# Causal mask of the second score pass: a matmul with the identity into PSUM in place of affine selects on GpSimd

**Trace summary.** The page is one execution under the profiler, slowest core; times in us unless marked ns, Lnnn a source line. Parts: engine busy times, 40 slices in busy tenths (PEclk is TensorE's granted clock), DMA queues, the critical chain, the costliest instruction groups (busy, mean ns, idle before and its releaser), DMA issues. The chain is left out here.

```text
span 1353.6 us, 32803 instructions
## 1 busy us (share of the span) xinstructions
PE 988.4 (73%) x9667; PEld 777.6 (57%) x9761; DVE 889.2 (66%) x2082; ACT 697.4 (52%) x1684; POOL 813.7 (60%) x958
## 2 busy tenths in 40 slices
PE   3557778767788777877878878876518999999800
PEld 2335656656566555665656656654317888888700
DVE  5565788887899878988788987885434222222176
ACT  2234455444455544645545554554227666666567
POOL 6444467766677666776667766665514555555565
PEclk9688898898899989999888988988759999999955
DMA  1576556765567655676556765572165222222165
GB/s 65 126 151 142 110 130 144 147 153 126 118 144 165 155 121 118 157 151 147 129 118 143 166 146 129 114 172 61 35 177 132 79 72 71 71 70 66 43 197 176
DMA packets 157656, 167.10 MB, mean 123 GB/s; under 512 B 13312, under 2 KB 109840, under 8 KB 157552
## 3 DMA queue, kind: packets, MB, share of 16 engines
q1 hardware_dynamic: 146448, 144.78, 47.4%
q0 software_dynamic: 8640, 17.97, 3.9%
q10 hardware_dynamic: 2464, 3.18, 0.8%
HBM read 95.14 MB, written 66.26 MB: 119 GB/s over the span
## 5 line engine op out<-in xcount | busy, mean ns | idle before, releaser
L553 ACT ACTIVATE p<-ps_exp 128x512 f32<-128x512 f32 x384 | 227.8, 598 | 344.4 <-PE ps_exp L1003 193.9
L685 DVE TENSOR_REDUCE row_max<-ps_max 128x2 f32<-128x512 f32 x256 | 174.4, 682 | 158.6 <-PE ps_max L982 133.4
L1301 POOL DMA_INDIRECT y_dram<-ys,xs x142 | 137.3, 967 | 153.6 <-DVE ys L1466 127.7
L401 POOL TENSOR_TENSOR rope_sum<-rope_cos,rope_sin 128x512 f32<-128x512 f32 x128 | 162.4, 1269 | 91.7 <-DVE rope_sin L729 90.1
L416 POOL TENSOR_SCALAR_AFFINE_SELECT p<-p 128x512 f32<-128x512 f32 x256 | 171.8, 695 | 67.4 <-ACT p L553 66.9
L980 PE MATMUL ps_max<-k_stack,q_stack 120*128 120x256 f16 x512 | 109.3, 298 | 125.2 <-DMA k_stack<-scratch 120.2
L450 POOL DMA_INDIRECT xs_dram<-x,row_no x128 | 129.3, 1010 | 32.5 <-issue 31.0
L1539 PE MATMUL ps_y<-w_sb,hid 128*128 x1136 | 144.3, 280 | 0.4 <-DMA w_sb<-w 0.4
L1455 DVE TENSOR_TENSOR xs_split<-xs,xs_split 128x256 f16<-128x256 f32 x71 | 30.2, 425 | 166.6 <-ACT xs_split L1340 166.6
L1539 PEld LDWEIGHTS ps_y<-w_sb,hid 128*128 128x128 f32 x1136 | 132.1, 192 | 3.9 <-issue 0.6
L980 PEld LDWEIGHTS ps_max<-k_stack,q_stack 120*128 120x128 f16 x512 | 47.0, 109 | 146.6 <-DMA k_stack<-scratch 61.1
(11 more groups left out here) (190 smaller groups left out, 2400.3 us busy)
## 6 DMA issues: line engine op xcount, KB each, us to landing
scratch<-parts SPq DMA_DIRECT2D x64, 640.0 KB, 9.9
k_stack<-scratch SPq DMA_DIRECT2D x32, 512.0 KB
q_stack<-scratch SPq DMA_DIRECT2D x32, 512.0 KB
xs<-xs_dram SPq DMA_DIRECT2D x71, 132.0 KB, 2.2
q_stack<-scratch SPq DMA_DIRECT2D x32, 256.0 KB
k_stack<-scratch SPq DMA_DIRECT2D x32, 256.0 KB
y<-y_dram SPq DMA_DIRECT2D x32, 256.0 KB, 3.3
x_in<-x SPq DMA_DIRECT2D x32, 128.0 KB, 9.6
```

Of the source, the lines that this page charges most:

```text
L401: g.tensor_tensor(rope_sum[:, s], rope_cos[:, s], rope_sin[:, s], ALU.add).then_inc(sum_done, 1)
L553: a.activation(dst, ps_exp[:, u % 2], ACT.Exp, scale=SCALE).then_inc(exp_done, 1)
L685: v.tensor_reduce(row_max[:, 1, h:h + 2], ps_max[:, u % 2].rearrange("p (h t) -> p h t", h=2), AX.X, ALU.max).then_inc(max_done, 1)
L1301: g.indirect_dma_start(out=y_dram, out_offset=bass.IndirectOffsetOnAxis(ap=xs[:, b.slot, r, C:C + 1].bitcast(I32), axis=0), in_=ys[:, b.sl ...
```

**Old kernel.**

| what | before |
| --- | --- |
| median of 3 runs (lowest, highest) | 1366.74 us (1361.62, 1369.95) |
| span of the profiled execution | 1353.6 us |
| busy share PE, DVE, ACT, POOL | 73%, 66%, 52%, 60% |
| 304 to 440 us of the span: busy PE, DVE, ACT, POOL | 108.5, 116.3, 70.7, 94.4 of 136 us |
| same stretch: granted clock of PE, share of DMA | 0.93, 0.62 |
| products with the probabilities, L1021, x1024: idle before them in all | 10.0 us, most of it for DVE resid L750 |
| mask product of the first pass, full clock | 0.27 us on 256 columns (L982), 0.38 us on 512 (L989) |
| start of such a product to the start of the next one | 0.11 us (585.77 to 585.88), 0.22 us (590.67 to 590.89) |

**Reference program.**

```python
def attention(x, W_kv, g_kv, W_kdec, W_vdec, W_q, W_qdec, W_krope, W_qrope, W_o):   # x: 32 x 256 x 128
    kv_c = x @ W_kv                                        # rank 32
    kv_c = kv_c * rsqrt(mean(kv_c * kv_c, -1) + 1e-6) * g_kv
    q_c = x @ W_q                                          # rank 64
    k_content, v = heads(kv_c @ W_kdec, 8), heads(kv_c @ W_vdec, 8)    # 16 heads
    q_content = heads(q_c @ W_qdec, 8)
    k_rope = rope(heads(x @ W_krope, 32)); q_rope = rope(heads(q_c @ W_qrope, 32))
    q, k = concat(q_content, q_rope), concat(k_content, k_rope)        # 40 per head
    scores = einsum('bhqd,bhkd->bhqk', q, k) / sqrt(40)
    scores = where(causal, scores, -inf)
    out = einsum('bhqk,bhkd->bhqd', softmax(scores), v)
    return merge_heads(out) @ W_o

def ffn(xt):                                               # 8 experts, top 2, hidden 512
    probs = softmax(xt @ gate_w.T); top_w, top_i = top_k(probs, 2)
    top_w = top_w / (top_w.sum(-1) + 1e-9)
    out_all = einsum(gelu(einsum(xt, w1) + b1), w2) + b2
    return (take(out_all, top_i) * top_w).sum(1)

x = layernorm(x + attention(x))
x = layernorm(x + ffn(x))
```

**Modification.**

`mask` and its four calls are taken out of GpSimd's step, and the semaphore `masked` with them. A second constant `causalT` (-1e30 where the key lies behind the query, in the transposed layout) is made at the start. Each unit of `scores_exp` ends with one more product, `identb` x `causalT`, accumulated into the same PSUM bank over its diagonal blocks: 256 columns for 8 of the 12 units, 512 for the other 4. The exponential then gives zero there. `pv` waits for the exponentials instead of the masks.

```diff
+        causalT = sb("causalT", [P, 4, P], BF16)
...
+                made(g.memset(causalT[:, :, :], 0.0))
...
+                made(g.affine_select(out=causalT[:, :, :], in_=causalT[:, :, :], compare_op=ALU.is_ge, fill=-1e30,
+                                     base=0, pattern=[[0, 4], [1, P]], channel_multiplier=-1))
...
-                def mask(b, a):
-                    exps, = counts(pool, UNITS * b.idx + 3 * a + 3)
-                    pool.wait_ge(consts_made, NCONSTS)
-                    wait(pool, exp_done, exps)
-                    for k, tile in enumerate((p0[:, 4 * a:4 * a + 4, 0:P], p1[:, 4 * a:4 * a + 4, :])):
-                        ins = g.affine_select(out=tile, in_=tile, compare_op=ALU.is_ge, fill=fill0, base=0,
-                                              pattern=[[0, 4], [1, P]], channel_multiplier=-1)
-                        ins.then_inc(masked, 1)
...
-                    if b := at(-1):
-                        mask(b, 2)
...
-                    if b := at(-1):
-                        mask(b, 3)
...
-                    if b := at(0):
-                        mask(b, 0)
...
-                    if b := at(0):
-                        mask(b, 1)
...
                     if r < 2:
                         for k in range(2):
                             h = 4 * grp + 2 * r + k
-                            ins = t.matmul(bank[:, k * T:(k + 1) * T], ks[:, h, 0:P], qs[:, h, :], start=True, stop=True)
+                            t.matmul(bank[:, k * T:(k + 1) * T], ks[:, h, 0:P], qs[:, h, :], start=(k == 0), stop=False,
+                                     skip_group_check=True)
+                        ins = t.matmul(bank.rearrange("p (h t) -> p h t", h=2)[:, :, 0:P], identb[:, :],
+                                       causalT[:, 0:2, :], start=False, stop=True, skip_group_check=True)
                     else:
                         for k in range(4):
                             h = 4 * grp + k
-                            ins = t.matmul(bank[:, k * P:(k + 1) * P], ks[:, h, P:T], qs[:, h, P:T], start=True, stop=True)
+                            t.matmul(bank[:, k * P:(k + 1) * P], ks[:, h, P:T], qs[:, h, P:T], start=(k == 0), stop=False,
+                                     skip_group_check=True)
+                        ins = t.matmul(bank, identb[:, :], causalT[:, :, :].rearrange("p a t -> p (a t)"),
+                                       start=False, stop=True, skip_group_check=True)
                     ins.then_inc(exp_in, 1)

                 def pv(b, half):
-                    pe.wait_ge(masked, b.idx * 8 + 4 * half + 4)
+                    pe.wait_ge(exp_done, b.idx * UNITS + 6 * half + 6)
```

More of the change, by code:

```diff
@@ L31 @@
 NWEIGHTS = 14
-NCONSTS = 20
+NCONSTS = 22
 E = 8
@@ L247, in attention @@
         exp_done = sem("exp_done")
-        masked = sem("masked")
         pv_done = sem("pv_done")
@@ L452, in scatter @@
                             in_=x1[:, b.slot, k, r], in_offset=None).then_inc(scattered[b.slot], 16)
-                fill0 = g.to_reg(0.0)
                 def step(at):
```

**Estimate beforehand.** The DMA loop, about 28 us a batch, was taken as the bound. Cost 0.3 us against 0.6 us back gave -0.3 us x 31 steps, some -9 us; removal 1 to 3 us, second constant about 1 us: 1358 us, range 1338 to 1378.

**Outcome.** New time over old: 1.0101, so slower.

| what | before | after |
| --- | --- | --- |
| median (lowest, highest), 4 runs each on one chip | 1364.18 us (1360.99, 1369.95) | 1381.42 us (1381.22, 1383.24) |
| ratio to before, 95% interval | 1 | 1.0101 (1.0057 to 1.0145) |
| span of the profiled execution | 1353.6 us | 1379.9 us |
| 304 to 440 us: busy PE, DVE, ACT, POOL | 108.5, 116.3, 70.7, 94.4 us | 106.5, 98.6, 64.5, 64.8 us |

The changed kernel is 1% slower; 1358 us (1338 to 1378) had been predicted. The medians alone are a factor of 1.0126 apart. With the selects put back (second experiment) the executions fall into two groups, four at 1375 to 1379 us (median 1377.5 us, 1.0068 of before) and six at 1391 to 1399 us, its ratio is worked out from the four and three of the six, and its profile was taken of one of the six.

The account below looks back on a forecast made before the run.

Parts of the forecast that it names:

- where the loop runs and what its parts are: Attention runs at the pace of a loop through the DMA, about 28 us a batch: 14.3, 10.6 and 3.1 us.
- the clock behind the load matters: Twelve rope products behind the load took 2.64 us after 3.38 us idle, 1.47 us after 1.25 us idle.
- The price of the product added between the load's arrival and the second maximum: Unit 8's product on TensorE, 0.22 us, double at half clock: cost about 0.3 us a step.
- the sign of the change in idle time: TensorE ahead of the stacked load: 1.1 us less idle, some steps keep full clock, 0.6 us a step back.
- the eight units of each batch that were counted: Products of units 0 to 7, about 1.1 us, come before the wait for the load and fit its 3.38 us.
- that nothing on the loop feels the selects: GpSimd's selects, 171.8 us in all, are not waited for on the loop; removing them gains only 1 to 3 us.
- The rival in the prediction: Units 8 to 10 at half clock push VectorE's chain 0.6 us a step, 1385 us; slower by over 1%: 0.20.

Follow-up runs that it names:

- second experiment: The changed kernel with the affine selects put back on GpSimd and pv's old wait for them: median 1392.77 us over ten executions, ratio to before 1.0110.

**Why the prediction was wrong.**

**The main cause.** The loop through the DMA sets the pace: stacked load, first use by TensorE, maxima, parking of q, next load. The larger part of what grew in the traces (0.55 of 0.96 us a step) is the stretch from the first use to the parking, 10.85 to 11.40 us, because TensorE is now below its full clock at the start of every such stretch, where before it had the full clock in six steps of 21. Those six took 9.1 us each but for one of 12.1, in which VectorE stood still; the other 15 took 11.35 us in the mean, close to the 11.40 us of the changed kernel. With TensorE kept busy ahead of the load by four unread float products, the changed kernel had the full clock in 18 of 21 steps, 10.05 us in this stretch, and took 1333.45 us instead of 1381.42; the kernel before with eight unread products took 1340.58 us instead of 1368.14. Over the 4 us behind three first uses of the kernel before (stretch, length, then busy us and instructions of PE, PEld, DVE, ACT and POOL, then granted clock, DMA share and GB/s):

```profile
585.54:589.54 4.00, 4.00 (x26) 3.14 (x27) 0.89 (x2) 1.11 (x2) 1.72 (x3) 0.65 0.37 121
671.63:675.63 4.00, 4.00 (x38) 3.31 (x39) 2.87 (x9) 1.97 (x4) 2.73 (x5) 1.00 0.33 110
756.07:760.07 4.00, 4.00 (x38) 3.30 (x39) 2.91 (x9) 1.96 (x4) 2.76 (x5) 1.00 0.39 131
```

and of the changed kernel, where no step is better than 0.66:

```profile
484.06:488.06 4.00, 4.00 (x20) 3.18 (x21) 0.89 (x2) 1.11 (x2) 0.00 (x0) 0.50 0.43 145
571.10:575.10 4.00, 3.98 (x23) 3.28 (x24) 0.89 (x2) 1.11 (x2) 0.00 (x0) 0.57 0.37 124
689.26:693.26 4.00, 4.00 (x20) 3.19 (x21) 0.89 (x2) 1.11 (x2) 0.00 (x0) 0.50 0.25 88
```

The idle times ahead of these six first uses are 3.38, 1.65, 1.25 and 4.27, 4.50, 5.03 us. 0.50 is the lower of TensorE's two levels, 1.2 GHz; at 1.00, 2.4 GHz, 38 products fit in the 4 us, at 0.50 only 20. The Trainium skill says in "TensorE: Matmul & The Clock Gate", section "HAM oscillation — how this bites in real kernels", that a wait for a DMA in each pass of a loop can lower the clock anew for each pass; the traces agree, with the clock below full behind 15 of 21 such waits before and behind 20 of 20 after.

**Right: where the loop runs and what its parts are.** The prediction read the DMA loop from the profile and cut it into issue to first use, first use to parking, and parking to the next issue (14.3, 10.6 and 3.1 us in the step it used); the means before are 14.19, 10.85 and 3.20 us. It also saw that the clock behind the load matters, and that 1.25 us of idle time left it high where 3.38 us did not (the first use with 1.25 us):

```profile
756.07 0.39 PE L980 MATMUL ps_max<-k_stack,q_stack 120*128 120x256 f16 x2 [1.25 <-DMA k_stack<-scratch]
```

The price of the product added between the load's arrival and the second maximum was about right: in steps at full clock the second maximum came 3.07 us behind the first use with it (changed kernel with the unread float products) against 2.91 us without, in steps at half clock throughout 5.76 against 5.44 us. That is 0.16 and 0.32 us; 0.3 us had been given.

**The step that failed: the sign of the change in idle time.** It was predicted that 1.1 us of new products ahead of the wait would shorten the idle time there, so that more steps keep the full clock and 0.6 us a step comes back. The idle time grew, from 2.89 to 4.65 us a step, and no step kept it. With the selects out and no products TensorE reached the wait 9.40 us behind the load's issue; with products 9.98; before 11.29. So the products lengthened its way by 0.58 us: of the eight units of each batch that were counted, only five (3 to 7, 0.66 us) stand between the issue of the load and the wait for it, the first three before the issue. The removal shortened the way by 1.89 us. In the middle of a step TensorE does not set its own pace: it waits for VectorE's maxima and for VectorE's row numbers. The other 0.44 us of the idle time is the later landing (below).

**The premise behind it that was wrong: that nothing on the loop feels the selects.** Their removal had been put at a gain of 1 to 3 us; alone it cost 10 us (1378.13 against 1368.14). No wait names them, but VectorE's operations did feel GpSimd. The comparison of the scores took 2.39 us before and 1.00 us after. Before, GpSimd and VectorE:

```profile
574.59 1.22 POOL L416 TENSOR_SCALAR_AFFINE_SELECT p<-p 128x512 f32<-128x512 f32 x2
575.78 1.14 POOL L407 TENSOR_TENSOR parts<-rope_sum,parts 128x512 f16<-128x512 f32 x1
576.89 1.26 POOL L401 TENSOR_TENSOR rope_sum<-rope_cos,rope_sin 128x512 f32<-128x512 f32 x1
```

```profile
575.92 2.39 DVE L775 TENSOR_TENSOR above<-score 128x128 f32<-128x128 f32 x1
578.23 0.28 DVE L776 TENSOR_TENSOR no_less<-score 128x128 f32<-128x128 f32 x1
```

After:

```profile
559.66 1.16 POOL L410 TENSOR_TENSOR parts<-rope_sum,parts 128x512 f16<-128x512 f32 x1 [0.91 <-ACT parts L479]
560.78 1.27 POOL L404 TENSOR_TENSOR rope_sum<-rope_cos,rope_sin 128x512 f32<-128x512 f32 x1
```

```profile
561.19 1.00 DVE L759 TENSOR_TENSOR above<-score 128x128 f32<-128x128 f32 x1
```

The comparison ends 0.16 us behind the rope sum (576.89 + 1.26 = 578.15) before, and 0.14 us behind it (562.05) after; an operation of the same size, started when these were over (the next row), takes 0.28 us. That the comparison stood until GpSimd's own operations were through is read from these ends. The selects had pushed GpSimd's two other operations onto it; without them it meets only the last 0.86 us of one. The Trainium skill states such a rule in "SBUF — State Buffer", section "Who interferes with whom": the port pair that the two engines share is an exclusive lock, and a VectorE instruction with two inputs in SBUF contends with a GpSimd instruction that reads SBUF. These rows agree: both inputs of the comparison are in SBUF.

**How the kernel before kept its clock.** Behind the slow comparison TensorE waited up to 1.0 us in the middle of the step for VectorE's row numbers (17.4 us in 19 steps). In five of the six steps with full clock behind the load, the clock had fallen just there (in one more it fell there too, and the 1.96 us of idle time left still ended at 0.57). Granted clock in the middle of an ordinary step and of such a one:

```profile
579.21:582.21 3.00, 2.83 (x31) 2.20 (x29) 2.93 (x9) 1.96 (x5) 2.45 (x4) 1.00 1.12 198
607.27:610.27 3.00, 3.00 (x18) 2.26 (x16) 2.25 (x6) 0.72 (x2) 2.36 (x4) 0.50 1.10 210
```

In the second TensorE came to the wait 12.4 us behind the issue instead of 11.0, had 1.6 us of idle time, and the clock was full behind the load. The slow phase lay where there was slack, not on the loop. Either half of the change takes this away: the removal, by which the comparison is fast (1378.13 us by itself, ratio 1.0073), and the products, with which half of that wait is left (8.7 us in 18 steps; ratio 1.0110 by themselves). With either half alone, and in the changed kernel, the clock in the middle is 1.0 in every step and the idle time ahead of the load at least 3.0 us. So the halves do not add up: together their ratio is 1.0101. That the 1.0 us wait brings the clock down in some steps is read from the coincidence in these traces; no run changed that wait alone.

**The rival in the prediction.** It named, as the way to a slower kernel, added products at half clock that push VectorE's chain by 0.6 us a step, to 1385 us. The growth of 0.55 us a step and 1381 us are near it, but mostly by another way: with the selects out and no product added the same stretch grew by 0.43 us (to 11.28), and the products add 0.12 us to that. What was lost is the full clock of the steps that had it.

**What stays open.** TensorE used the load 0.44 us later behind its issue (14.63 against 14.19), which is close to half of what a step grew; in both kernels the use follows the landing by 0.13 us, so the load lands later. With GpSimd's second scatters moved from 5.6 to 12.1 us behind the issue it was 14.71 us. The kernel before with eight unread products has 14.39, the changed one with four unread float products 14.58 and is the fastest of all. In one step before and one after, from issue to first use, the DMA engines are busy throughout (share 1.00, the number ahead of the last) and move fewer GB/s after (the last number):

```profile
571.21:585.54 14.33, 9.77 (x118) 7.83 (x119) 14.14 (x26) 8.02 (x22) 12.28 (x15) 1.00 1.00 191
556.58:571.12 14.54, 10.04 (x123) 8.13 (x122) 11.85 (x26) 7.82 (x22) 9.09 (x10) 1.00 1.00 183
```

Neither the cause nor whether it belongs to the change is settled. The traced executions differ by 26.3 us, the medians by 17.2. The traced span of before, 1353.6 us, is shorter than any timed execution of it (1359.93 us and more, a time being 1.7 us above its span), and its granted clock of 0.886 is above the 0.872 to 0.885 of 26 timed ones. So this trace shows the gap too large, and an ordinary execution may have fewer than six steps at full clock.

**What to carry to other kernels.**

An engine's idle time in front of a DMA that sets the pace is not empty: what TensorE does in it sets the clock of the serial stretch behind it, and here unread products in it were worth 2% of the kernel before (1368.14 to 1340.58 us) and 3.5% of the changed one (1381.42 to 1333.45 us). They must not bring a stop of their own: 16 of them in each step of the changed kernel made it slower (1404.66 us). Before work is taken off an engine that nobody waits for, look at which operations of its neighbour stretch beyond their usual time beside it, and ask what becomes of the time that they give back: if it flows into such a wait, it can cost instead of pay. Compare the granted clock right behind the wait, step by step; the mean over the span (0.886 before, 0.883 after) hides it.

**What the hardware did that was not expected.**

- Comparisons of 128 x 128 values on VectorE took 0.28, 1.00 or 2.39 us, by what GpSimd was doing; no wait in the profile tells it, only the duration.
- TensorE can stand still at the turn of its loop, every third step: 8.18 us with 16 unread products (and their weight loads) in each step, 7.8 to 9.0 us at four turns with the selects put back, nothing visible with 4 float products in 8 instructions. Queue q8, of kind "instruction", goes with it: 95 packets and 75 in the two kernels with stops, 38 to 40 in all others. With the selects put back it moved two packets in the stop from 449.9 to 458.9 us and none from 624 to 724 us, and the turn in between (first use at 637.3 us) had no stop. So the stops are times of fetching TensorE's code, as far as this coincidence shows; no run changed the fetching alone. VectorE has such stops in the kernel before as well, 24.7 us in five of the steps between 300 and 840 us.
- In five steps of the kernel before a low clock where TensorE had slack (0.50 to 0.52) went with less idle time ahead of the load (1.3 to 1.8 us) and the full clock behind it.
